# Two rotary attention layers: output product in plain fp32 without operand splits, and three evictions or divisions moved between VectorE and ScalarE

**Profiler page.** The page is one execution under the profiler, slowest core; times in us unless marked ns, Lnnn a source line. Parts: engine busy times, 40 slices in busy tenths (PEclk is TensorE's granted clock), DMA queues, the critical chain, the costliest instruction groups (busy, mean ns, idle before and its releaser), DMA issues. The chain is left out here.

```text
span 2914.7 us, 55727 instructions
## 1 busy us (share of the span) xinstructions
PE 2321.4 (80%) x17758; PEld 2026.2 (70%) x17882; DVE 1959.1 (67%) x5284; ACT 1656.5 (57%) x5876; POOL 934.1 (32%) x1072
## 2 busy tenths in 40 slices
PE   1221699999969998998479983888888879999966
PEld 1010599999957777777359983777777769999844
DVE  3876466666667777777677773887887846555544
ACT  3221477777656555565237763777777745555521
POOL 0524233333323333333245534444444300010010
PEclk9555799999989999999679996999999989999988
DMA  5002200000000000000347762111111010000000
GB/s 220 23 26 66 88 6 4 5 4 5 2 1 1 0 0 0 0 0 0 138 135 249 250 189 76 16 14 16 14 15 16 4 35 6 5 5 5 4 1 29
DMA packets 64763, 122.05 MB, mean 42 GB/s; under 512 B 11085, under 2 KB 51312, under 8 KB 62520
## 3 DMA queue, kind: packets, MB, share of 16 engines
q0 software_dynamic: 23568, 63.85, 8.1%
q1 hardware_dynamic: 41128, 57.40, 5.6%
HBM read 99.65 MB, written 24.18 MB: 42 GB/s over the span
## 5 line engine op out<-in xcount | busy, mean ns | idle before, releaser
L571 ACT ACTIVATE p<-bank,nm 128x128 f32<-128x128 f32 x1280 | 451.4, 384 | 41.7 <-DVE nm L748 41.1
L944 POOL TENSOR_TENSOR work<-work 128x512 f32<-128x512 f32 x128 | 163.5, 1277 | 626.2 <-DVE work L677 626.2
L146 PE MATMUL bank<-weights_b_r,qko_r 128*128 128x256 f32 x1792 | 290.6, 290 | 0.0
L571 ACT ACTIVATION_READ_ACCUMULATOR p<-bank,nm 128x1 f32 x1280 | 286.7, 224 | 0.0
L386 PE MATMUL bank<-ident,p 128*128 128x128 f32 x1280 | 205.1, 284 | 80.9 <-DVE p L763 36.7
L738 DVE TENSOR_REDUCE nmr<-bank 128x4 f32<-128x512 f32 x384 | 250.5, 679 | 10.1 <-PE bank L369 9.3
L471 PE MATMUL bank<-work,weights_a 128*128 128x128 f32 x2048 | 253.4, 277 | 1.2 <-ACT qko L602 0.7
L471 PEld LDWEIGHTS bank<-work,weights_a 128*128 128x128 f32 x2048 | 248.2, 194 | 7.6 <-ACT qko L602 0.9
L146 PEld LDWEIGHTS bank<-weights_b_r,qko_r 128*128 128x128 f32 x1792 | 244.5, 193 | 0.6 <-DVE qko_r L732 0.4
L386 PEld LDWEIGHTS bank<-ident,p 128*128 128x128 f32 x1280 | 143.2, 142 | 136.9 <-DVE p L796 55.7
L359 PE MATMUL bank<-qko 64*128 64x128 f32 (+1 forms) x2560 | 219.5, 286 | 8.4 <-ACT p L571 4.2
(11 more groups left out here) (393 smaller groups left out, 5920.1 us busy)
## 6 DMA issues: line engine op xcount, KB each, us to landing
moe_out<-work SPq DMA_DIRECT2D x47, 256.0 KB, 2.7
weights_b<-l0a_wg_in SPq DMA_DIRECT2D x1, 2304.0 KB, 11.1
X<-x_in SPq DMA_DIRECT2D x1, 2048.0 KB, 18.4
weights_a<-l0x_wq_in SPq DMA_DIRECT2D x1, 2048.0 KB, 11.9
weights_a<-l0x_wo_in SPq DMA_DIRECT2D x2, 1024.0 KB, 18.8
work<-ctxT_in SPq DMA_DIRECT2D x32, 64.0 KB, 1.8
work<-ctx_in SPq DMA_DIRECT2D x32, 64.0 KB, 1.7
weights_b<-l0f_wq_in SPq DMA_DIRECT2D x1, 2048.0 KB, 8.7
```

Of the source, the lines that this page charges most:

```text
L146: mm = nc.tensor.matmul(out, x, y, start=(first and n == 0), stop=(last and n == len(ops) - 1), **kw)
L571: e = nc.scalar.activation(B.p[:, h % 2, a, b * P:(b + 1) * P], PSs[a][:, b * P:(b + 1) * P], ACT.Exp, bias=B.nm[:, j:j + 1], scale=sc, ac ...
L944: nc.gpsimd.tensor_tensor(B.qr[:, :], B.t1[:, :], B.t2[:, :], ALU.add).then_inc(q_roped.sem, 1)
```

**Old kernel.**

- time, median of 3 runs: 2914.45 us (2912.08 to 2916.14)
- the profiled execution: 2916.44 us, span 2914.7 us
- busy: TensorE / VectorE / ScalarE / GpSimd: 80% / 67% / 57% / 32%
- l0f, stretch of 1000 to 1100 us: TensorE / VectorE / ScalarE: 90.22 / 75.72 / 59.80 us of 100
- l1a, stretch of 2100 to 2200 us: TensorE / VectorE / ScalarE: 87.55 / 81.21 / 74.44 us of 100
- l1a, 64 steps: low part of the attended values (line 777), first and last start: 1826.4 and 2364.7 us, so 8.54 us a step

**Computes.**

```python
# l0f: 32 heads of 64, 8 kv heads
q, k = _rope(q, k)
scores = jnp.where(causal, einsum(q, k) / sqrt(64), -1e30)
attn = softmax(scores, -1)
x = x + (attn @ v) @ wo
# l1a: 16 heads of 128, each split in two halves of 64
a1 = softmax(s1); a2 = softmax(s2)
diff = relu(a1 - lam * a2)
diff = diff / (sum(diff, -1) + 1e-6)
out = (diff @ v) @ Wo
```

**Patch.** In l0f and l1a the output product becomes four fp32 matmuls with unsplit operands, in place of twelve fp32r ones. ScalarE then writes the attended values once, and VectorE's subtraction for the low part goes, as does the split of `wo`. In l0f the second half of the turned probabilities is copied out of PSUM by ScalarE, behind the exponentials, and no longer by VectorE. In l1a the last division (diff by its sum) was one VectorE multiplication of 128x512; it becomes four 128x128 ScalarE activations with a scale per row, behind the exponentials; the copy of the turned probabilities moves behind the copy of v.

```diff
-            "wo": Weights(heads(a[:, 8192:12288]), heads(ra(4096, 8192)), heads(ra(8192, 12288))),
+            "wo": Weights(heads(a[:, 8192:12288])),
...
-    n_splits = 0 if L.name == "l1x" else N if L.ctx else N + 1
+    n_splits = 0 if L.name == "l1x" else N
+    whole_out = L.rope
...
-                        mm = product(nc, PY[:, 0:D], [(parts(lambda t: t[:, h % 2, b * P:(b + 1) * P], B.oT),
-                                                       both(lambda t: t[:, h * 4 + b, :], W["wo"])) for b in range(4)],
-                                     first=(h == 0), last=(h == N - 1), skip_group_check=True)
+                        if whole_out:
+                            for b in range(4):
+                                mm = nc.tensor.matmul(PY[:, 0:D], B.oT32[:, h % 2, b * P:(b + 1) * P], W["wo"].raw[:, h * 4 + b, :],
+                                                      start=(h == 0 and b == 0), stop=(h == N - 1 and b == 3),
+                                                      skip_group_check=True)
...
# ScalarE
-                    nc.scalar.activation(B.oT[0][:, g % 2, :], PO[:, :], ACT.Copy).then_inc(oT_high.sem, 1)
+                    if whole_out:
+                        nc.scalar.activation(B.oT32[:, g % 2, :], PO[:, :], ACT.Copy).then_inc(oT_ready.sem, 1)
...
                     e.then_inc(exped.sem, 1)
+                if on(3) and halves == 2:
+                    act.wait_ge(*p_turned((s - 3) * halves + 2))
+                    nc.scalar.activation(B.pT[:, 1, :], PPT[:, :], ACT.Copy).then_inc(pT_ready.sem, 1)
...
                 if on(3) and diff:
-                    copy_pT(s)
+                    h = (g - 3) % N
+                    act.wait_ge(*k_rs(s - 2))
+                    for b in range(4):
+                        m = nc.scalar.activation(B.p[:, h % 2, 0, b * P:(b + 1) * P], B.p[:, h % 2, 0, b * P:(b + 1) * P],
+                                                 ACT.Copy, scale=B.rs[:, 4 + b:5 + b])
+                    m.then_inc(p_ready.sem, 1)
                 if on(0) and diff:
                     copy_v(s, g)
+                if on(3) and diff:
+                    copy_pT(s)
...
# VectorE
-                if on(4) and not diff:
+                if on(4) and not whole_out:
                     dve.wait_ge(*oT_high(s - 3))
                     nc.vector.tensor_tensor(B.oT[1][:, g % 2, :], PO[:, :], B.oT[0][:, g % 2, :].bitcast(F32),
                                             ALU.subtract).then_inc(oT_ready.sem, 1)
...
-                    dve.wait_ge(*k_rs(s - 2))
-                    pn = B.p[:, h % 2, 0, :].rearrange("p (b k) -> p b k", b=4)
-                    nc.vector.tensor_tensor(pn, pn, B.rs[:, 4:8].unsqueeze(2).broadcast_to([P, 4, P]),
-                                            ALU.mult).then_inc(p_ready.sem, 1)
...
-                if on(3) and halves == 2:
-
-                    dve.wait_ge(*p_turned((s - 3) * halves + 2))
-                    nc.vector.tensor_copy(B.pT[:, 1, :], PPT[:, :]).then_inc(pT_ready.sem, 1)
...
-                if on(4) and diff:
-                    dve.wait_ge(*oT_high(s - 3))
-                    nc.vector.tensor_tensor(B.oT[1][:, g % 2, :], PO[:, :], B.oT[0][:, g % 2, :].bitcast(F32),
-                                            ALU.subtract).then_inc(oT_ready.sem, 1)
```

More of the change, by code:

```diff
@@ L117, in weight_plan @@
             "wkv": Weights(grouped(b[:, 6144:8192]), grouped(ra(4096, 6144)), grouped(rb(6144, 8192))),
-            "wo": Weights(heads(b[:, 8192:12288]), heads(ra(6144, 10240)), heads(rb(8192, 12288))),
+            "wo": Weights(heads(b[:, 8192:12288])),
         }
@@ L409, in output @@
                             pe.wait_ge(*oT_ready(s - 4))
-                        if isinstance(i, int) and i == 1 and g == 1 and n_splits > N:
-                            pe.wait_ge(*w_split(n_splits))
                         if h == 0:
                             pe.wait_ge(*y_read(i))
-                        mm = product(nc, PY[:, 0:D], [(parts(lambda t: t[:, h % 2, b * P:(b + 1) * P], B.oT),
-                                                       both(lambda t: t[:, h * 4 + b, :], W["wo"])) for b in range(4)],
-                                     first=(h == 0), last=(h == N - 1), skip_group_check=True)
+                        if whole_out:
[3 more added lines that the diff above has]
+                                                      skip_group_check=True)
+                        else:
+                            mm = product(nc, PY[:, 0:D], [(parts(lambda t: t[:, h % 2, b * P:(b + 1) * P], B.oT),
+                                                           both(lambda t: t[:, h * 4 + b, :], W["wo"])) for b in range(4)],
+                                         first=(h == 0), last=(h == N - 1), skip_group_check=True)
                         if h == N - 1:
@@ L554, in step @@
                     act.wait_ge(*attended(s - 3))
-                    nc.scalar.activation(B.oT[0][:, g % 2, :], PO[:, :], ACT.Copy).then_inc(oT_high.sem, 1)
+                    if whole_out:
+                        nc.scalar.activation(B.oT32[:, g % 2, :], PO[:, :], ACT.Copy).then_inc(oT_ready.sem, 1)
+                    else:
+                        nc.scalar.activation(B.oT[0][:, g % 2, :], PO[:, :], ACT.Copy).then_inc(oT_high.sem, 1)
                 if on(3) and not diff:
@@ L994, in attention @@
         made.update({xT_high: T + 1})
-    made.update({oT_high: G})
+    if not whole_out:
+        made.update({oT_high: G})
     if splits:
@@ L2457, in program @@
         B.qT2 = tuple(chip.over("qko", k * 2 * GW, 2 * GW).rearrange("p (b n) -> p b n", b=2) for k in range(2))
+        B.oT32 = B.qko[:, 4 * GW:6 * GW].rearrange("p (b n) -> p b n", b=2)
         B.pT2 = tuple(chip.over("pT", k * GW, GW) for k in range(2))
```

**Forecast.** It took both layers as bound by a loop through TensorE's fixed order, in l1a decided by the division. 95 (l1a) + 16 (l0f) - 8 (unsplit `wo`) and some 10 us for the clock made about +113: 3028 us, 2985 to 3075.

**After the run.** The edit cost 6.8% of the run time.

| | before | after |
|---|---|---|
| time, median of 4 runs | 2914.93 us (2912.08 to 2916.14) | 3113.02 us (3107.89 to 3115.75) |
| ratio | | 1.0679, 95% interval 1.0665 to 1.0692 |
| l0f, first to last of its 64 rotary steps | 811.6 to 1374.1: 562.5 us | 812.7 to 1388.6: 575.9 us |
| l1a, first to last of its 64 rotary steps | 1778.9 to 2335.7: 556.8 us | 1794.4 to 2521.1: 726.7 us |

The kernel became 198.1 us slower. l0f lost 13.4 us and l1a 169.9 us between the starts in the table (63 steps each); of the rest, 13.7 us lie behind l1a's last start, mostly in its draining steps.

A forecast was written before the change was run, and what follows sets the result against it.

The forecast's parts named there:

- the multiplication of one ordinary step's loss by 64: In l1a: some 1.5 us more a step than 8.54 us, or 95 us over 64 steps.
- The loop of l1a's ordinary step: Score, exponentials, division behind them (ended at +7.4 us), turning p, output product, next score at about +10 us.
- The term for the granted clock: Some 10 us for a lower granted clock if TensorE idles more.
- 95 + 16 - 8: 95 us lost in l1a, 16 us lost in l0f, 8 us given back by unsplit `wo` in both layers.
- 16 us for an output product of 1.85 us in place of 1.6: In l0f: the fp32 output product on the layer's loop takes 0.25 us more a step, 16 us.
- 4 us back for the unsplit weight: Unsplit `wo` gives back about 4 us at the start of each layer.
- The strongest rival: In l1a VectorE, 81% busy, sets the step; 1.4 us less work gives 7.5 us, about 2855 us; faster 0.05.

**Why the prediction was right in direction and 85 us short.**

The main cause: in l1a the last division of the probabilities was moved behind eight exponentials in ScalarE's order, so that TensorE gets p, and behind it the output product and the next score, only when all of them are done. Moved alone into the kernel before, the division cost 168.6 us of the 198.1. With everything else of the change kept and the division put back on VectorE, the kernel took 2930.6 us, 14.3 us above before. And kept on ScalarE but ahead of the exponentials it took 2971.0 us: the place behind the exponentials was worth 142 us, and the move to ScalarE ahead of them about 40 (with the later copy of the turned probabilities, which was not taken apart).

The forecast was 3028 us, 113 us above before, at most 3075; the time was 3113.0 us. The step that failed is the multiplication of one ordinary step's loss by 64, with the clock put at only 10 us: the late output product also stopped VectorE once in each tile, and the lower clock cost four times its term.

**The loop of l1a's ordinary step was right.** The forecast counted it from score to score as about 10 us, 1.5 us more than a mean step before of 8.54 us, 95 us in all. Ordinary steps came to 10.26 and 10.48 us, 1.6 us above the 8.7 us of a tile's mean step before. (The 8.54 us took in the shorter draining steps.) Inside the loop the division was sized too small: 0.8 us had been estimated from the pace of the exponentials, and the four activations take 1.33 us. The Trainium skill ("Perfetto Trace Analysis", section "Optimizing Scalar/DVE Operations") gives each ScalarE instruction an overhead of about 93 ns on SBUF and says that larger operations can help if the engine is saturated. No run here takes that overhead apart; what the traces show is one multiplication of 0.69 us on VectorE before and four activations of 1.33 us on ScalarE after. TensorE's wait for p grew from 0.17 us in a step before to 2.72 us in one after.

**That every step is an ordinary one was wrong; this step of the argument lost 46 us.** The 1.5 us was multiplied by 64, and rarer steps were put at nothing extra without a reason. But once in a tile VectorE adds the residual, which needs the output product of that same step, and in VectorE's order it stands ahead of the differential probabilities that ScalarE's relu waits for. Before, the output was early: VectorE waited there 4.9 us in all of l1a. After, it waited 83.1 us. In one such step it stood 4.04 us, the relu waited 3.57 us, and the next exponentials began 6.44 us after the score, not 3.83; in full tiles these steps took 13.4 to 14.5 us. With only the residual moved behind those probabilities the time fell from 3113.0 to 3066.7 us. The Trainium skill ("PSUM — Partial Sum Buffer", section "Engine vs sequencer instructions") says that the queues of ScalarE, VectorE and GpSimd are strictly first in, first out. This trace agrees: in that step VectorE stood idle from 2161.2 to 2165.2 us, though the exponentials, whose sums its next work needs, had ended at 2161.5.

**The term for the granted clock was sized at 10 us and measured over 40.** In l1a the mean granted clock was 0.91, against 0.98 in the stretch of 1850 to 2320 us before. It falls behind some of TensorE's waits: in one tile of the kernel with the residual moved, it was 0.95 in a stretch in which TensorE worked for 1.78 of 4.50 us, and 0.78 in the next. An output product of 1.89 us took 3.62 us where the granted clock was 0.50, about the double, as between 2.4 and 1.2 GHz. It fell on the output product and the next score, for which the loop waits. Of four waits of 2.7 us in a tile two were followed by the lower clock and two were not; what decides stays open. Filled with 20 idle transpositions, the wait left the clock at 0.99, and the time was 41.5 us less; with the residual moved as well, 43.2 us less, at a clock of 1.00. The Trainium skill ("Perfetto Trace Analysis", section "Matmul Optimizations") says that the matmul engine scales its power with utilization, so that matmuls should come back to back. These two runs agree, with 41.5 and 43.2 us less once the hole was filled.

These terms explain the total. With the residual moved and the wait filled, the kernel took 3023.5 us, 108 us above before, near the forecast's own 103 us without its clock term (95 + 16 - 8). That it comes so near is partly luck: the new step was 10.3 us and not 10, the old one 8.7 us and not 8.54, and the two errors partly cancel. The other 89.5 us are the two effects that the forecast left out or sized too small.

**l0f was right.** Forecast: 16 us for an output product of 1.85 us in place of 1.6 (1.68 in the trace), on the loop of that layer, and 4 us back for the unsplit weight. Measured: 1.89 us, a step of 9.17 us against 8.88, a first tile 4.2 us shorter (34.8 against 39.0 us), and the layer 13.4 us longer. In l1a, with the division back on VectorE, the first tile was 5.3 us shorter. The eviction moved to ScalarE does not show as a wait that sets the step: TensorE still ends up waiting for the softmax division (0.37 and 0.54 us, 0.60 before).

**The strongest rival fell.** It was that VectorE, at 81% the busiest engine but TensorE, sets l1a's step. Its busy time fell by 163 us over the kernel and the time rose. With the division back on VectorE and its subtraction of 0.68 us a step still gone, a tile of l1a took 35.3 us against 34.7 before: less work on VectorE by itself did not shorten the step.

What stays open: in the sum of the parts run alone (168.6 + 14.3 us) 15 us are missing. The traces put most of them on the longer output product: behind a late p it adds 0.30 us to each ordinary step of l1a (10.26 against 9.96 us), with an early p the whole rest of the change added 0.6 us a tile. The fp32 product was not run by itself.

**What to carry to other kernels.**

Before work goes to an engine with time to spare, read where in that engine's order it will stand: the wait of its reader becomes all that stands ahead of it. The same four activations cost 55 us ahead of eight exponentials and 198 us behind them, the rest of the change included in both. When a loop is stretched so, look in each engine's order for rarer operations that wait for its late end (here one residual in four steps), and look at the granted clock of what TensorE does behind a hole: here it fell behind some of them, and that cost over 40 us.

**What had not been expected of the hardware.**

More work on TensorE made the kernel faster: about 2.3 us of matmuls a step whose results are overwritten, put in a wait of 2.7 us, raised the granted clock of l1a from 0.91 to 0.99 and cut the time by 41.5 us.
